# Token mixing in a fused decoder block: one shared H on ScalarE with difference and multiply-add on VectorE, and a new order of calls

**Profile.** One profiled execution on the slowest core, in us unless ns is written; L12 is line 12 of the kernel. 1 busy time (PEld: TensorE's weight loads), 2 busy tenths in 40 slices (PEclk: granted clock), 3 DMA queues, 4 the chain that ended last, 5 costly groups with the idle time before them and its releaser, 6 DMA issues.

```text
span 648.8 us, 12761 instructions
## 1 busy us (share of the span) xinstructions
PE 572.7 (88%) x3815; PEld 452.8 (70%) x3816; DVE 421.5 (65%) x821; ACT 379.5 (58%) x646; POOL 180.8 (28%) x257
## 2 busy tenths in 40 slices
PE   0689878899999999999989968996989999999981
PEld 0478667788888888888978857854656666666661
DVE  3553685989789788878798787743445444545440
ACT  4687878988778888796694655422323232333320
POOL 3211333421361216310233201501222223322232
PEclk9989987999999999999999979999999999999995
DMA  6999621342244443184659989639767877777762
GB/s 223 401 410 364 257 94 34 124 131 86 88 133 145 153 141 128 56 295 174 198 159 307 383 209 316 258 86 174 114 112 124 117 120 112 121 114 120 120 104 34
DMA packets 126016, 110.92 MB, mean 171 GB/s; under 512 B 95504, under 2 KB 108688, under 8 KB 125584
## 3 DMA queue, kind: packets, MB, share of 16 engines
q1 hardware_dynamic: 118816, 100.85, 53.8%
q0 software_dynamic: 7152, 9.44, 8.8%
HBM read 45.19 MB, written 45.09 MB: 139 GB/s over the span
## 4 chain that ended last, share of the span: by engine, by line
PE 51%; DMA 24%; issue 8%; DVE 5%; ACT 5%; SPq 3%; POOL 2%; POOLq 1%; ACTq 0%; DVEq 0%
DMA out<-m_y,m_to 20%; PE psum L1212 13%; PE psum L1117 13%; PE psum L1110 12%; PE psum L1238 6%; PE psum L1104 2%; DMA xs<-xrow 2%; PE psum L1246 2%; PE psum L1248 2%; PE psum L1247 2%; DMA m_hT<-m_parts 1%; SPq L255 1%; PE psum L1186 1%; DMA xin<-x 1%; SPq L316 1%
## 5 line engine op out<-in xcount | busy, mean ns | idle before, releaser
L1212 PE MATMUL psum<-xs,Ws 128*128 128x256 f16 x960 | 114.5, 275 | 11.3 <-DMA xs<-xrow 6.3
L1212 PEld LDWEIGHTS psum<-xs,Ws 128*128 128x128 f16 x960 | 94.3, 99 | 25.9 <-issue 7.4
L481 POOL DMA_INDIRECT out<-m_y,m_to x39 | 60.7, 1556 | 165.9 <-DMA out<-m_y,m_to 115.8
L1246 PE MATMUL psum<-W,m_x 128*128 x234 | 80.5, 344 | 10.7 <-issue 10.3
L1247 PE MATMUL psum<-W,m_x 128*128 x234 | 80.4, 344 | 0.0
L1248 PE MATMUL psum<-W,m_x 128*128 x234 | 80.4, 344 | 0.0
L1024 DVE TENSOR_TENSOR m_h<-m_sg,psum 128x512 f32<-128x512 f32 x39 | 26.8, 688 | 63.3 <-PE psum L1248 60.6
L1110 PE MATMUL psum<-c_mk_,aw_c 128*128 128x256 f32 x256 | 60.5, 382 | 1.7 <-DVE g_h L992 0.8
L1117 PE MATMUL psum<-aw_c,c_st_ 128*128 128x256 f32 x256 | 59.7, 388 | 0.7 <-ACT c_st_ L580 0.7
L670 ACT ACTIVATE m_sg<-psum 128x512 f32<-128x512 f32 x39 | 23.3, 597 | 63.2 <-PE psum L1248 63.2
L1246 PE MATMUL psum<-W,m_hT 128*128 x195 | 53.6, 275 | 5.7 <-DMA m_hT<-m_parts 5.6
(11 more groups left out here) (213 smaller groups left out, 1201.7 us busy)
## 6 DMA issues: line engine op xcount, KB each, us to landing
raw<-expert_w SPq DMA_DIRECT2D x40, 480.0 KB, 4.1
rows<-zeros SPq DMA_DIRECT2D x32, 544.0 KB, 10.7
pairs<-pair SPq DMA_DIRECT2D x32, 480.0 KB, 4.8
W<-pairs SPq DMA_DIRECT2D x7, 1920.0 KB
xin<-x SPq DMA_DIRECT2D x8, 256.0 KB, 3.3
xres<-x SPq DMA_DIRECT2D x8, 256.0 KB, 3.4
ctxin<-ctx SPq DMA_DIRECT2D x8, 256.0 KB, 3.0
out<-x SPq DMA_DIRECT2D x8, 256.0 KB, 2.0
```

The source lines that it names most:

```text
L481: g.indirect_dma_start(out=out, out_offset=bass.IndirectOffsetOnAxis(ap=M["to"][at6][:], axis=0), in_=M["y"][at6 % 3][:], in_offset=None, ...
L1212: last = pe.matmul(ps[:, m * TOK:(m + 1) * TOK], Ws[:, s, part, at:at + P], x_part[c], start=(c == 0 and part == 0 and x_part is high), st ...
L1246: pe.matmul(ps, x_of(0, c), w_of(0, c), start=(c == 0), stop=False)
```

**Old kernel.**

| | us |
|---|---|
| median of the three runs | 653.54 |
| lowest and highest run | 647.7, 655.24 |
| span of the profiled execution | 648.8 |
| TensorE (PE) busy | 572.7 (88%) |
| VectorE (DVE) busy | 421.5 (65%) |
| ScalarE (ACT) busy | 379.5 (58%) |
| GpSimd (POOL) busy | 180.8 (28%) |
| mean granted TensorE clock | 0.971 |

**Task.**

```python
h = _layer_norm(x, ln1_g, ln1_b)
hh = _time_shift(h)
k = (h * tm_mk + hh * (1 - tm_mk)) @ Wk.T
v = (h * tm_mv + hh * (1 - tm_mv)) @ Wv.T
r = (h * tm_mr + hh * (1 - tm_mr)) @ Wr.T
...
h = _layer_norm(x, ln2_g, ln2_b)
hh = _time_shift(h)
kk = (h * cm_mk + hh * (1 - cm_mk)) @ Wkey.T
kv = jax.nn.silu(kk) @ Wval.T
sr = jax.nn.sigmoid((h * cm_mr + hh * (1 - cm_mr)) @ Wcr.T)
```

**Patch.** Before, ScalarE wrote two scaled copies of the transposed tokens for every mix, the share of the token itself and that of its successor (`late`, one column further), with products of gain, shift and share as scale and bias, and VectorE added them. After, ScalarE writes H once for a layer norm, with gain and shift, into a padded tile; VectorE takes the difference of neighbouring tokens, and for each mix one multiply-add for each half of the channels. The table `mixes` and the vector operations that filled it are gone; the buffers `h` and `d` take the place of the `late` tiles. The order of calls of all five engines and `BANK` are laid out anew.

```diff
@@ ScalarE
-            def parts(now, late, src, name, ready):
-                m = MIXES.index(name)
+            def turned_h(h, src, ln, ready):
                 for c in range(HC):
-                    piece = src[:, c * TOK:(c + 1) * TOK].rearrange("p (n t) -> p n t", n=NS)
-                    act_fn(now[:, c, :].rearrange("p (n t) -> p n t", n=NS), piece, ACT.Identity, bias=mixes[:, 2, m, c:c + 1], scale=mixes[:, 1, m, c:c + 1])
-                    last = act_fn(late[:, c, :, 1:T1], piece, ACT.Identity, bias=mixes[:, 4, m, c:c + 1], scale=mixes[:, 3, m, c:c + 1])
+                    last = act_fn(h[:, c, :, 1:T1], src[:, c * TOK:(c + 1) * TOK].rearrange("p (n t) -> p n t", n=NS), ACT.Identity,
+                                  bias=V[ln + "_b"][c], scale=V[ln + "_g"][c])
                 last.then_inc(ready, 1)
...
+            def t_h(i):
+                act.wait_ge(S["t_turned"], i + 1)
+                for n in "kvr":
                     after(act, S["t_mix" + n], i)
-                    parts(F["mix" + n], F["late" + n], pF, "tm_m" + n, S["t_parts_" + n])
+                turned_h(F["h"], pF, "ln1", S["t_h"])
@@ VectorE
-            def mix(now, late, ready):
-                v.tensor_tensor(now[:].rearrange("p c (n t) -> p (c n) t", n=NS), now[:].rearrange("p c (n t) -> p (c n) t", n=NS),
-                                late[:, :, :, 0:T].rearrange("p c n t -> p (c n) t"), ALU.add).then_inc(ready, 1)
+            def step_of_h(d, h, ready):
+                v.tensor_tensor(d[:].rearrange("p c n t -> p (c n) t"), h[:, :, :, 1:T1].rearrange("p c n t -> p (c n) t"),
+                                h[:, :, :, 0:T].rearrange("p c n t -> p (c n) t"), ALU.subtract).then_inc(ready, 1)
+
+            def mix(dst, d, h, share, ready):
+                for c in range(HC):
+                    last = v.scalar_tensor_tensor(dst[:, c, :].rearrange("p (n t) -> p n t", n=NS), d[:, c], V[share][c], h[:, c, :, 0:T], ALU.mult, ALU.add)
+                last.then_inc(ready, 1)
...
+            def t_d(i):
+                dve.wait_ge(S["t_h"], i + 1)
+                for n in "kvr":
+                    after(dve, S["t_mix" + n], i)
+                step_of_h(F["d"], F["h"], S["t_d"])
+
             def t_mix(n):
                 def step(i):
-                    dve.wait_ge(S["t_parts_" + n], i + 1)
-                    mix(F["mix" + n], F["late" + n], S["t_mix" + n])
+                    dve.wait_ge(S["t_d"], i + 1)
+                    after(dve, S["t_" + n], i)
+                    mix(F["mix" + n], F["d"], F["h"], "tm_m" + n, S["t_mix" + n])
...
@@ TensorE, the order of calls, its beginning
-            t_turn(0); t_k(0); t_v(0); t_r(0); t_o(0); t_turn(1); t_k(1); t_v(1); t_r(1); c_turn(0); t_o(1); c_kk(0)(0)
-            c_kk(1)(0); c_cr(0); c_kk(2)(0); c_kk(3)(0); c_kv0(0); t_turn(2); c_kv1(0); t_k(2); c_turn(1); t_v(2); t_r(2)
...
+            t_turn(0); t_k(0); t_r(0); t_v(0); t_o(0); c_turn(0); c_kk(0)(0); c_kk(1)(0); c_kk(2)(0); c_kk(3)(0); c_cr(0)
+            t_turn(1); c_kv0(0); t_k(1); t_r(1); t_v(1); c_kv1(0); t_o(1); d_turn(0); c_turn(1); c_kk(0)(1); c_kk(1)(1)
...
@@ SyncE, the order of DMA issues, near its end
-            load_raw(3)(9); store_pair(1)(9); store_pair(2)(8); load_raw(0)(9); load_weights(5); turn_shared_x(7); load_weights(6)
...
+            load_weights(3); load_weights(2); turn_shared_x(6); store_base(5); load_weights(5); load_weights(6)
+            turn_shared_x(7); load_raw(2)(9); store_pair(0)(9); store_base(6); store_pair(2)(9); first_x(); store_base(7)
```

More of the change, by code:

```diff
@@ L54 @@
 ROUTES = ITEMS // 2
[L56 to L62, removed]
+BANK = dict(t_k=(0, 2, 3, 1, 0, 3, 2, 3), t_v=(0, 2, 1, 1, 2, 1, 2, 3), t_r=(1, 1, 1, 3, 1, 0, 2, 1),
+            c_kk0=(0, 2, 3, 0, 1, 1, 0, 0), c_kk1=(1, 1, 1, 1, 3, 2, 3, 2), c_cr=(2, 1, 1, 0, 0, 0, 2, 0),
+            c_kk2=(2, 0, 2, 0, 1, 2, 1, 0), c_kk3=(1, 3, 1, 1, 3, 1, 3, 2), d_lg=(1, 1, 3, 0, 0, 3, 1, 3),
+            e_g0=(0, 3, 3, 3, 0, 2, 2, 3), e_u0=(1, 2, 2, 3, 0, 2, 3, 2), e_g1=(0, 0, 3, 2, 1, 0, 2, 3),
+            e_g2=(3, 2, 0, 2, 0, 2, 3, 2), e_g3=(1, 1, 1, 1, 3, 3, 1, 0), e_u1=(2, 3, 0, 0, 2, 1, 1, 0),
+            e_g4=(1, 3, 1, 0, 0, 3, 2, 3), e_u2=(0, 0, 2, 0, 1, 0, 0, 1), e_u3=(2, 3, 3, 3, 2, 1, 2, 3),
+            e_u4=(0, 0, 0, 2, 1, 2, 3, 2), r_prefix=(1, 1, 3, 3))
@@ L64 @@
 VECS = ["ln1_g", "ln1_b", "ln2_g", "ln2_b", "tm_mk", "tm_mv", "tm_mr", "cm_mk", "cm_mr", "tm_first", "w", "u"]
-SEMS = """waited_dve waited_pool waited_sp consts router_in x_in xres_in ctx_in ident neg_first pool_consts zero_cols w_row mixes
-    t_stats t_mv t_rs_chain t_rs t_rs2 t_xn t_hn t_turned t_parts_v t_parts_r t_parts_k t_mixv t_mixr t_mixk t_v t_r t_k t_tanh
+SEMS = """waited_dve waited_pool waited_sp consts router_in x_in xres_in ctx_in ident neg_first pool_consts zero_cols w_row
+    t_stats t_mv t_rs_chain t_rs t_rs2 t_xn t_hn t_turned t_h t_d t_mixv t_mixr t_mixk t_v t_r t_k t_tanh
@@ L101, in build @@
         padded = [P, HC, NS, T1]
+        padded_off = [P, HC, NS, T]
         seqs = [P, SEQS, T]
@@ L164, in build @@
                 st=p1("t_st", [P, NS, 6]), mv=p1("t_mvt", [P, NS, 2]), r=p1("t_rr", [P, 7, NS]),
-                xn=p1("t_xnt", tokmaj), hn=p1("t_hnt", tokmaj), **{"late" + n: p1("t_late" + n, padded) for n in "kvr"},
+                xn=p1("t_xnt", tokmaj), hn=p1("t_hnt", tokmaj), h=p1("t_ht", padded), d=p1("t_dt", padded_off),
                 mixv=p1("t_mv_", chan), mixr=p1("t_mr_", chan), mixk=p1("t_mk_", chan), th=p1("t_th", chan),
@@ L174, in build @@
                 st=p1("c_st", [P, NS, 6]), mv=p1("c_mvt", [P, NS, 2]), r=p1("c_rr", [P, 3, NS]),
-                xs=p1("c_xst", tokmaj), hn=p1("c_hnt", tokmaj), **{"late" + n: p1("c_late" + n, padded) for n in "kr"},
+                xs=p1("c_xst", tokmaj), hn=p1("c_hnt", tokmaj), h=p1("c_ht", padded), d=p1("c_dt", padded_off),
                 mixk=p1("c_mk_", chan), mixr=p1("c_mr_", chan),
@@ L347, in _ @@
[L347 to L350, removed]
@@ new lines, in _ @@
+            zero_rows(7)(1); zero_rows(1)(1); zero_rows(0)(1); zero_rows(3)(1); zero_rows(2)(1); load_x_item(1)
+            zero_rows(5)(1); zero_rows(4)(1); zero_rows(6)(1); load_raw(3)(0); zero_rows(7)(2); zero_rows(1)(2)
+            zero_rows(0)(2); zero_rows(3)(2); zero_rows(2)(2); zero_rows(5)(2); zero_rows(4)(2); zero_rows(6)(2)
+            zero_rows(7)(3); zero_rows(1)(3); zero_rows(0)(3); zero_rows(3)(3); zero_rows(2)(3); zero_rows(5)(3)
+            zero_rows(4)(3); zero_rows(6)(3); load_residual_x(1); load_raw(2)(0); load_x_item(2); load_raw(1)(1)
@@ new lines, in _ @@
+            load_raw(0)(1); load_raw(3)(1); load_residual_x(2); load_x_item(3); load_ctx(1); load_raw(2)(1); load_raw(1)(2)
+            load_x_item(4); store_pair(1)(2); load_raw(3)(2); turn_shared_x(0); load_raw(0)(2); load_residual_x(3)
+            load_ctx(2); load_x_item(5); load_raw(2)(2); store_pair(0)(2); store_pair(3)(2); load_raw(1)(3)
+            turn_shared_x(1); load_raw(0)(3); store_pair(2)(2); load_residual_x(4); store_pair(1)(3); load_raw(3)(3)
+            load_raw(2)(3); store_pair(0)(3); store_pair(3)(3); load_raw(1)(4); load_ctx(3); load_x_item(6); store_base(0)
@@ new lines, in _ @@
+            store_pair(1)(4); load_raw(3)(4); load_raw(0)(4); store_pair(2)(3); load_residual_x(5); store_pair(3)(4)
+            load_raw(1)(5); load_raw(2)(4); store_pair(0)(4); store_pair(1)(5); load_raw(3)(5); load_x_item(7)
+            load_raw(0)(5); store_pair(2)(4); load_ctx(4); store_base(1); turn_shared_x(2); load_raw(2)(5); store_pair(0)(5)
+            turn_shared_x(3); store_pair(3)(5); load_residual_x(6); load_raw(1)(6); load_raw(0)(6); store_pair(2)(5)
+            store_pair(1)(6); load_raw(3)(6); load_ctx(5); store_base(2); load_raw(2)(6); store_pair(0)(6); store_pair(3)(6)
@@ new lines, in _ @@
+            load_raw(1)(7); load_residual_x(7); load_raw(0)(7); store_pair(2)(6); store_pair(1)(7); load_raw(3)(7)
+            turn_shared_x(4); load_weights(0); load_weights(1); load_raw(2)(7); store_pair(0)(7); store_pair(3)(7)
+            load_raw(1)(8); load_ctx(6); store_base(3); load_raw(0)(8); store_pair(2)(7); store_pair(1)(8); load_raw(3)(8)
+            turn_shared_x(5); load_raw(2)(8); store_pair(0)(8); store_pair(3)(8); load_raw(1)(9); load_ctx(7); store_base(4)
+            store_pair(1)(9); load_raw(3)(9); load_raw(0)(9); store_pair(2)(8); store_pair(3)(9); load_weights(4)
@@ L565, in c_hn, with c_h @@
                 normalise(lambda n: [C["hn"][:, n, :]], x1[i % 2], C["r"], S["c_hn"])
[L567 to L570, removed]
+            def c_h(i):
+                act.wait_ge(S["c_turned"], i + 1)
+                for n in "kr":
                     after(act, S["c_mix" + n], i)
-                    parts(C["mix" + n], C["late" + n], pC, "cm_m" + n, S["c_parts_" + n])
-                return step
+                turned_h(C["h"], pC, "ln2", S["c_h"])
             def c_silu(j):
@@ new lines, in _ @@
```

(99 more changed lines are left out.)

156 lines of the change are left out of this document (30 added, 126 removed).

**Predicted.** TensorE was taken to bound the kernel while the items run. From 653.5 us, 10 came off for idle time at the start, 5 were added behind item 0 and 2 at the end: 650 us, range 637 to 664.

**After the run.** The edit cost 2.5% of the run time.

The changed kernel takes 669.61 us (median of four runs, 666.77 to 677.17), the kernel before 653.75 us in the same comparison (median of four). The ratio is 1.025, with a 95% interval of 1.0173 to 1.0328: slower, and outside the predicted range. The profiled execution spans 666.2 us, where the one before spanned 648.8.

The account below looks back on a forecast made before the run.

Parts of the forecast that it names:

- ScalarE's relief: While items run: ScalarE writes 4 halves per item instead of 20, saving 73 us at most, shortening nothing where TensorE is full.
- VectorE gains 22 us of work: Over eight items: five additions out, two differences and ten multiply-adds in, +2.8 us per item, 22 us in all.
- slack left for this: Between 200 and 250 us: VectorE's 41.8 us in 50 rises to about 45, under TensorE, with little slack.
- The rival in which VectorE becomes what all wait for: VectorE, at 90% and in order, delays mixes, scans and gates: some 12 us lost, 665 us; slower by over 1%: 0.26.
- Only the order matters: Whole kernel: TensorE stays the bound and VectorE under it, so only the order of calls counts; no size of its own.
- the 33 us idle at the start: TensorE's first 100 us: some 10 us of this idle time can go, as ScalarE no longer holds back layer norms.
- One new hole, behind item 0: TensorE awaits item 0's channel mix before turning item 1: some nine short operations, 5 us more than before.
- the sum: Whole kernel: 653.5 - 10 + 5 + 2, about 650 us, no change that matters.
- The 2 us at the end: At the end, the last shared tokens are turned behind two loads of weights: some 2 us lost.

**Why the prediction was wrong.**

The main cause of the measured 2.5% is the new order of calls, with the bank table that goes with it, and not the new mix: with the new mix in the old order of calls the kernel took 653.82 us beside 652.43 for the kernel before, a ratio of 1.0001 (0.9968 to 1.0033). With the old mix in the new order it took 710.78 us, 1.0864. Through the new order TensorE stood idle for 9.20 us more ahead of the routed blocks, and was busy for 8.04 us more with the same 2529 matmuls (378.82 to 386.86), as those behind the holes ran at the lower clock (0.94 granted on the mean, 0.97 before). Together that is the 17.24 us by which the routed blocks start later.

- That ScalarE's relief shortens nothing where TensorE is full: right. With the new mix in the old order it gained nothing. Its size was put at 73 us at most; ScalarE's busy time fell by 44.2 (379.5 to 335.3), and by 57.3 in the old order.
- That VectorE gains 22 us of work: right, 21.6 (421.5 to 443.1), though in part by luck, as it was 16.6 in the old order (421.5 to 438.1). That it has slack left for this: right, too. The rival in which VectorE becomes what all wait for gave 665 us, near the measured time, for a reason that does not hold: in the old order VectorE was busy for 46.73 of 50 us, and TensorE still for 49.97.
- "Only the order matters": right for the loss, though in the new order the old mix would have cost some 41 us more. The step that failed is the next one, that of the 33 us idle at the start some 10 can go, "as ScalarE no longer holds back the layer norms". None went: TensorE's idle time in the first 100 us rose from 32.9 to 35.1 us, and with the new mix in the old order it was 32.8. The waits that mattered were for chains through VectorE, GpSimd and ScalarE. From an item's turn to its first product TensorE waited 2.80 us with either mix, and the 5.71 us ahead of item 0's second turn passed mostly on VectorE and GpSimd, for whose result ScalarE's norm waited. What fills such a hole is another item's work, and the new order had none there.
- One new hole, behind item 0, was put at 5 us, an estimate for which no rows were given. That one was about right: by an estimate from the timeline TensorE was 3.3 us further behind than before when 30 us of its work were done, and 4.9 us came back there when item 1 was moved into the hole. What the sum put at nothing are the other holes of the new order and the clock. Behind the time mix of item 1 TensorE lost 13.3 us, of which 8.90 were idle; at 100 us of work it was 10.5 us later than before, and at 360 it was 17.7. Behind the holes matmuls ran at the lower level, 0.42 instead of 0.22 us each.
- The 2 us at the end, for the last tokens that are turned behind two loads of weights: the wait was there and larger, 4.50 us. But a wait of 6.35 us, which the kernel before had for the tokens of the item ahead, fell to 0.5 us, so that the waits for these loads came to 5.9 us in all, as against 6.3. The later order lost its 7.2 us in places that were not looked at, such as one conversion on ScalarE, listed behind a scan's exponential: TensorE waited 3.84 us for what comes of it.

What stays open: how the loss is shared between head and later order. By the account of TensorE's work the head makes some six tenths. With the new mix throughout, the new order up to the first shared expert and the old one behind it took 1.0223 times the kernel before, and the reverse 1.0338, or 1.0226 once ScalarE's evictions at the join came earlier, so that each half costs; but these kernels have losses of their own where the orders meet. Moving item 1 into the hole behind item 0 gained an unclear 0.4% (1.0212 against 1.025, intervals overlapping). The lists of the five engines and the bank table were always changed together, so what each of them adds is not shown.

**What to carry to other kernels.**

Test a change of arithmetic in the old order of calls first, and a new order with the old arithmetic: here the two runs gave 1.0001 and 1.0864, and told at once which of the two made the loss. For engines that work through fixed lists, price a new order by the work of other items that TensorE has during each chain, and add the slow matmuls behind each hole to the hole. A call that waits for something far away (a load, another stage's scan) holds back all that is listed behind it, however short it is.
